# Gating token by token: one more DMA transpose, no transposes of y, and a new order on every engine

## The chip, the cores and the metric

The kernel runs on one core of one Trainium2 chip. The metric is the device time of one execution in microseconds (us). Its engines run side by side, each with its own queue of instructions taken in order: PE (TensorE, matmuls; its weight loads are listed as PEld), DVE (VectorE), ACT (ScalarE), POOL (GpSimd) and SP (SyncE), which here only issues DMAs. Engines meet at semaphores alone: an instruction may wait until another engine has counted up to a number.

## The reference

The input x is 2 sequences of 8192 tokens with 512 features, in float32. Two blocks follow one another, each added to its input after a layernorm:

```
n  = layernorm(x)
z  = sigmoid(n @ W_z + b_z)          # 512 columns: 256 "fast", 256 "slow"
h  = scan(1 - z, z * (n @ W_h + b_h))   # h[t] = (1-z[t])*h[t-1] + z[t]*ht[t], along the tokens
y  = sigmoid(h @ W_g + b_g) * h
t  = x + layernorm(y)
u  = layernorm(t) @ Hadamard(512)
q  = round(u / s) * s, s = max|u| / 7 of each token   # 4 bit levels
f  = q @ ternary(weight).T
out = t + layernorm(f)
```

The scan runs along the tokens, so it wants channels on the partitions and tokens along the free axis. The layernorms, the Hadamard product's scale and the output run over the features, so they want tokens on the partitions. Somewhere between the scan and the layernorm of y the data must be transposed.

## The kernel before

The tokens are cut into chunks of 512, taken from the two sequences in turn. A chunk has 4 *items*. For the first stages an item is a block of 128 output channels for all 512 tokens; for the later stages, and for x, it is a tile of 128 tokens with all 512 features. There are N = 128 items. The program is a software pipeline of *slots*: slot s runs each stage on item s + lag, and a table of lags at the head of the file (G = -4 for the gate product, SUM = -14 for the last sum, and so on) says which. Within a slot each engine's stages stand in an order written out by hand (the functions `slot` at the foot of each engine's block; `tail` has the order for the slots from 128 on, in which the last items are worked off). All slots are unrolled. Constants of the lags are the only "planner".

Products in near-float32 are made of three float16 passes: each operand is split into a high and a low half, and hi x hi, hi x lo and lo x hi are summed in one PSUM bank. With 4 blocks of the inner dimension this is 12 matmuls of 512 columns for each of the three products, z (bank Z), h (bank H) and gate (bank G), all issued by `three` (L1106).

What one item goes through, with the lines that issue it:

- x is loaded by DMA (L309), bn_stats (L985) and POOL's small operations (L472 to L483, with a power of -1/2 at L474) give mean and rstd; ACT normalises (L615) and makes the high half (L678), DVE the low half (L1004), a DMA transpose brings it to channels on partitions (L340).
- PE makes the z and h products. ACT takes the sigmoids z and 1 - z (L633, L639), DVE multiplies (L990) and scans (L997).
- The scan's result is split again (ACT L698, DVE L908). The gate product has W_g as the stationary operand, so its result has channels on the partitions, all 512 tokens along the free axis, and the bias is one number for each partition in the sigmoid's instruction (ACT L599). DVE multiplies gate and state (L932).
- PE transposes y back in float32, 4 blocks of 128x128 for one tile of 128 tokens (L1151, bank Y). DVE takes its statistics (L925) and makes t (L976) straight from that bank, with the sum of t beside it.
- ACT normalises t (L658). The 512 wide Hadamard transform is two butterfly steps on POOL (L491 to L501) and a 128x128 product on PE (L1192, L1193, bank K), with a split (L627, L942) and a DMA transpose (L350) between.
- DVE finds the largest level (L960) and its scale (L966, L971), ACT scales and rounds into float32 with a large constant added (L649), POOL subtracts the constant and narrows to bfloat16 (L508, L509), a DMA transposes (L360), and PE multiplies with the ternary weights (L1137, bank F, 4 matmuls). DVE scales it (L919), ACT takes the spread (L669) and normalises (L691), DVE adds (L913), SP stores (L315).

Bank F, bank G and the result buffers have one copy each in the steady slots; the x ring holds 32 tiles and is refilled with 1 MB, 4 tiles, in every fourth slot. In the tail from item 118 on (`wide`), the transposes of t and of the levels are done on PE, with copies by ACT, in place of the DMA.

## Time and profile before

| | |
|---|---|
| median of 3 runs | 1299.6 us (1299.54 to 1299.84) |
| the profiled execution's own time | 1299.3 us |
| its span in the trace | 1297.2 us, 24302 instructions |
| PE busy | 96% |
| DVE busy | 88% |
| ACT busy | 80% |
| POOL busy | 79% |
| DMA queue of SP (q1) | 50.0% of 16 engines |
| mean granted clock of TensorE | 0.996 |

The span runs from the first to the last instruction of the trace; the time of the execution holds 2.1 us more around it. The busy share is of the whole span: the opening (weights are loaded, scaled and split) and the tail pull it down. Matmuls overlap in the array, so the duration of one (0.38 us) is longer than the distance from one to the next; distances are what counts on PE.

### The profile page before, as it was taken

How to read it: one execution, taken by the hardware profiler on the slowest of the kernel's cores; microseconds unless marked ns; L12 is line 12 of the kernel's file. 1: busy time of each engine (PE TensorE's matmuls, PEld its weight loads, DVE VectorE, ACT ScalarE, POOL GpSimd, SP SyncE). 2: the span in 40 equal slices, each digit the busy share in tenths (PEclk: the TensorE clock that was granted, in tenths of full speed). 3: DMA queues.
4: the chain of work that ended last, by engine and by line, in shares of the span. 5: the costliest groups of instructions: out<-in, count | busy, mean ns of one | idle time of the engine just before them, and what ended most of it. 6: DMA issues, size and time to landing. Idle time of an engine off the chain costs nothing.

```text
span 1297.2 us, 24302 instructions
## 1 busy us (share of the span) xinstructions
PE 1244.0 (96%) x6648; PEld 631.7 (49%) x6769; DVE 1136.9 (88%) x2644; ACT 1042.2 (80%) x1846; POOL 1019.4 (79%) x2097
## 2 busy tenths in 40 slices
PE   3999999999999999999999999999999999999885
PEld 1445555555555555555555555555555555555442
DVE  6878989999998999999999899998999989998785
ACT  5657888888888888888888888888888888887776
POOL 1226888888888888888888888888888888888744
PEclk9999999999999999999999999999999999999998
DMA  8533455456556555655555555464564554434211
GB/s 250 132 100 77 97 128 130 107 116 139 124 131 134 123 107 122 135 130 126 139 119 102 130 127 138 119 135 116 111 136 119 138 127 99 102 89 94 64 45 65
DMA packets 363054, 153.20 MB, mean 118 GB/s; under 512 B 326684, under 2 KB 329128, under 8 KB 362920
## 3 DMA queue, kind: packets, MB, share of 16 engines
q1 hardware_dynamic: 360280, 148.50, 50.0%
q10 hardware_dynamic: 2640, 3.15, 0.7%
q8 instruction: 55, 0.90, 0.3%
q14 instruction: 79, 0.65, 0.2%
HBM read 38.08 MB, written 33.55 MB: 55 GB/s over the span
## 4 chain that ended last, share of the span: by engine, by line
PE 92%; issue 2%; ACT 2%; DMA 1%; DVE 1%; POOL 1%; SPq 0%; ACTq 0%; POOLq 0%; DVEq 0%
PE bankZ L1106 25%; PE bankG L1106 25%; PE bankH L1106 25%; PE bankF L1137 7%; PE bankY L1151 4%; PE bankK L1192 2%; PE bankK L1193 2%; DMA y<-in_W_zs 1%; DMA qT<-q 0%; ACT squares_out L669 0%; ACT squares_out L664 0%; DMA xT<-tT 0%; POOL rsqrt L474 0%; PE bankK L1189 0%; PE bankK L1188 0%
## 5 line engine op out<-in xcount | busy, mean ns | idle before, releaser
L1106 PE MATMUL bankZ<-xT,wz_hi 128*128 128x512 f16 x1024 | 305.7, 380 | 6.7 <-DMA xT<-tT 5.1
L1106 PE MATMUL bankH<-xT,wh_hi 128*128 128x512 f16 x1024 | 304.6, 379 | 0.0
L599 ACT ACTIVATE bankG<-bankG,raw_biases,inverse_scales 128x512 f32<-128x512 f32 x128 | 96.1, 751 | 150.1 <-PE bankG L1106 150.1
L1106 PE MATMUL bankG<-h_hi,wg_hi 128*128 128x512 f16 x512 | 194.1, 379 | 1.8 <-DVE h_lo L908 1.8
L1106 PE MATMUL bankZ<-xT,wz_lo 128*128 128x512 f16 x512 | 194.6, 380 | 0.0
L1106 PE MATMUL bankG<-h_hi,wg_lo 128*128 128x512 f16 x512 | 194.1, 379 | 0.0
L1106 PE MATMUL bankH<-xT,wh_lo 128*128 128x512 f16 x512 | 194.1, 379 | 0.0
L1106 PE MATMUL bankG<-h_lo,wg_hi 128*128 128x512 f16 x512 | 194.1, 379 | 0.0
L509 POOL TENSOR_SCALAR q<-q_plus_magic 128x512 bf16<-128x512 f32 x118 | 176.6, 1496 | 0.0
L1106 PEld LDWEIGHTS bankH<-xT,wh_hi 128*128 128x128 f16 x1024 | 100.1, 98 | 120.9 <-DVE h_scaled L997 0.5
L997 DVE TENSOR_TENSOR_SCAN h_scaled<-one_minus_z,h_scaled,bankH 128x512 f32<-128x512 f32 x120 | 152.1, 1267 | 0.6
L474 POOL TENSOR_TENSOR rsqrt<-var_eps,minus_half 128x4 f32<-128x4 f32 (+3 forms) x139 | 135.4, 974 | 10.9
L1106 PEld LDWEIGHTS bankZ<-xT,wz_hi 128*128 128x128 f16 x1024 | 100.2, 98 | 88.0 <-DVE wz_lo L816 5.5
L649 ACT ACTIVATE q_plus_magic<-bankK,magic,q_inverse 128x512 f32<-128x512 f32 x118 | 91.7, 777 | 59.8 <-DVE q_inverse L971 59.7
L919 DVE SCALAR_TENSOR_TENSOR bankF<-bankF,w_row 128x512 f32<-128x512 f32 x121 | 84.7, 700 | 53.9 <-PE bankF L1137 53.8
L960 DVE TENSOR_REDUCE absmax<-bankK 128x1 f32<-128x512 f32 x128 | 88.4, 690 | 37.0 <-PE bankK L1193 33.7
L1137 PE MATMUL bankF<-ternary,qT 128*128 128x512 bf16 x365 | 98.7, 379 | 12.3 <-ACT qT L684 4.1
L658 ACT ACTIVATE tn<-x_ring,minus_mean_rstd,rstd 128x512 f32<-128x512 f32 x128 | 104.0, 812 | 0.5 <-POOL minus_mean_rstd L483 0.4
L633 ACT ACTIVATE z<-bankZ,z_bias,z_scale 128x512 f32<-128x512 f32 x128 | 99.4, 777 | 5.1 <-PE bankZ L1106 5.1
L990 DVE SCALAR_TENSOR_TENSOR bankH<-bankH,h_bias,z 128x512 f32<-128x512 f32 x128 | 95.9, 749 | 8.5 <-PE bankH L1106 8.3
L639 ACT ACTIVATE one_minus_z<-bankZ,z_bias,z_scale 128x512 f32<-128x512 f32 x128 | 99.1, 774 | 0.0
L615 ACT ACTIVATE bankA<-x_ring,minus_mean_rstd,rstd 128x512 f32<-128x512 f32 x120 | 93.0, 775 | 2.5 <-POOL minus_mean_rstd L483 2.5
(179 smaller groups left out, 2960.5 us busy)
## 6 DMA issues: line engine op xcount, KB each, us to landing
x_ring<-in_x SPq DMA_DIRECT2D x32, 1024.0 KB, 5.7
out_dram<-x_ring SPq DMA_DIRECT2D x128, 256.0 KB, 2.2
xT<-x_split SPq DMA_TRANSPOSE x124, 3.2
tT<-t_split SPq DMA_TRANSPOSE x118, 3.1
qT<-q SPq DMA_TRANSPOSE x118, 2.5
raw_g<-in_W_g SPq DMA_DIRECT2D x1, 1024.0 KB, 6.1
x_ring<-in_weight ACTq DMA_DIRECT2D x1, 1024.0 KB, 5.4
y<-in_W_zf ACTq DMA_DIRECT2D x1, 512.0 KB, 7.5
```

Source lines behind the costliest of these rows:

```text
L474: gp.tensor_tensor(rt[:, cols_], ve[:, cols_], mhalf[:, cols_], ALU.pow).then_inc(pool, 1)
L509: gp.tensor_scalar(q16[:, :], qv[:, :], MAGIC, None, ALU.subtract).then_inc(q_ready, 1)
L599: nc.scalar.activation(pG[:, :], pG[:, :], ACT.Sigmoid, bias=raw_b[:, 2, b:b + 1], scale=inv[:, 2:3]).then_inc(gate_ready, 1)
L615: nc.scalar.activation(x_bank(k)[:, :], x_tile(k), ACT.Identity, bias=bias, scale=scale)\
L633: nc.scalar.activation(z_sb[:, :], pZ[:, :], ACT.Sigmoid, bias=z_bias[:, 0, b:b + 1], scale=z_scale[:, 0:1]).then_inc(z_ready, 1)
L639: nc.scalar.activation(a_sb[:, :], pZ[:, :], ACT.Sigmoid, bias=z_bias[:, 1, b:b + 1], scale=z_scale[:, 1:2]).then_inc(a_ready, 1)
L649: nc.scalar.activation(qv[:, :], pK[:, :], ACT.Identity, bias=(magic_bits if wide(k) else magic)[:, 0:1], scale=qi[:, kj:kj + 1]).then_inc ...
L658: nc.scalar.activation(tn[:, :], x_tile(k), ACT.Identity, bias=nb[:, bj, 2:3], scale=rs[:, bj, 2:3]).then_inc(tn_ready, 1)
L990: v.scalar_tensor_tensor(pH[:, :], pH[:, :], h_bias[:, b:b + 1], z_sb[:, :], ALU.add, ALU.mult).then_inc(zh_ready, 1)
L997: v.tensor_tensor_scan(hs[:, c, b, :], a_sb[:, :], pH[:, :], 0.0 if first else hs[:, c, b, D - 1:D], ALU.mult, ALU.add).then_inc(h_ready, 1)
L1106: last = nc.tensor.matmul(ps[:, :], *operands[n], start=n == 0, stop=n == 3 * NB - 1)
L1137: last = nc.tensor.matmul(f_bank(k)[:, :], qT[:, p, b * P:(b + 1) * P], tern[:, b, :], start=b == 0, stop=b == NB - 1)
```

## The change

The gate is computed token by token. The stationary operand of the gate product is now a 128-token block of the state's halves (kept in one buffer, `h_split`), and W_g moves, so the result has tokens on the partitions and 512 features along the free axis. What that brings with it:

- A fourth DMA transpose for each item: SP transposes the state's two halves, 128 x 1024 float16 (`state_transposed`, lag SD = -1). POOL adds the two transposed halves to a float32 state with tokens on the partitions (`state_joined`, lag SJ = -6), and DVE's `gated` multiplies with that.
- The gate's bias now runs along the free axis. It becomes a thirteenth pass of the gate product: a matmul of 512 columns with a stationary block of ones and a matrix of bias rows, made in the opening (a broadcast load of b_g and 10 DVE operations in slot 4).
- The 4 float32 transposes of y on PE, and bank Y's role in them, are gone. DVE's `y_stats` and `t_sum` read y from SBUF. Bank Y becomes a second bank of the gate product, bank T a second one of the ternary product.
- The levels are narrowed by ACT (`levels_narrowed`) instead of POOL. The levels' transposes stay with the DMA in the tail too.
- The ring is refilled tile by tile, 256 KB in every slot, behind each store, in place of 1 MB in every fourth.
- All lags are new, every engine's order in a slot is new, the gate product's passes are spread over the slot in three pieces, and the tail has its own lags for each stage (`due`).

The core of the diff:

```diff
-XS, XN, XH, XL, XD = 6, 4, 4, 4, 4
-G, GL, Y, YT, YS, T, TM, TV = -4, -4, -5, -8, -9, -9, -10, -10
+XS, XN, XH, XL, XD = 5, 5, 4, 4, 4
+G1, G2, G3, GL, Y, YS, T, TM, TV = -5, -5, -5, -6, -6, -6, -7, -8, -8
...
+            def state_transposed(k):
+                c, b = k % BODY // NB, k % NB
+                sp.wait_ge(h_lo_ready, k + 1)
+                if k >= 1:
+                    sp.wait_ge(hT_in, k * 16)
...
+                dst = hT[:, c, :, :, b * P:(b + 1) * P].rearrange("p h i t -> p (h i) t")
+                sp.dma_start_transpose(dst, h16[:, c, b, :, :].rearrange("p h d -> p (h d)")).then_inc(hT_in, 16)
...
+            def state_joined(k):
+                c, i = k % BODY // NB, k % NB
+                gp.wait_ge(hT_in, chunk_end(k) * 16)
+                if k >= 1:
+                    gp.wait_ge(y_ready, k)
...
+                gp.tensor_tensor(hj[:, :], hT[:, c, 0, i, :], hT[:, c, 1, i, :], ALU.add).then_inc(hj_ready, 1)
...
-            def levels_narrowed(k):
-                gp.wait_ge(qv_ready, k + 1)
-                if after(k, 1):
-                    gp.wait_ge(qT_in, k * 16)
-                gp.tensor_tensor(carrier[:, 4:5], magic[:, :], magic[:, :], ALU.mult)
-                gp.tensor_scalar(q16[:, :], qv[:, :], MAGIC, None, ALU.subtract).then_inc(q_ready, 1)
+            def levels_narrowed(k):
+                act.wait_ge(qv_ready, k + 1)
+                if k >= 1:
+                    act.wait_ge(qT_in, k * 16)
+                nc.scalar.activation(q16[:, :], qv[:, :], ACT.Copy, bias=-MAGIC).then_inc(q_ready, 1)
...
-                v.scalar_tensor_tensor(x_tile(k), y_bank(k)[:, :], rs[:, bj, 1:2], x_tile(k),
-                                       ALU.mult, ALU.add, accum_out=y_sum[:, 0, :]).then_inc(t_ready, 1)
+                v.scalar_tensor_tensor(x_tile(k), yb[:, k % 2, :], rs[:, (k - LY) % BODY, 1:2], x_tile(k),
+                                       ALU.mult, ALU.add, accum_out=y_sum[:, 0, :]).then_inc(t_ready, 1)
...
+                operands = [(w, m) for b in range(NB) for w, m in pairs(b)]
+                if bias is not None:
+                    operands.append((ones16[:, :], bias))
...
-            def y_transposed(k, kj):
...
-                    for b in range(NB):
-                        last = nc.tensor.transpose(y_bank(k)[:, b * P:(b + 1) * P],
-                                                   yb[:, c, b, i * P:(i + 1) * P], ident[:, :])
-                    last.then_inc(yT_ps, 1)
...
+            def refill(k):
...
+                sp.dma_start(ring[:, step % held, c, i, :], x_t[c, step + held, i, :, :]).then_inc(x_more, 16)
```

On PE, where one slot ends and the next begins. Before, the last gate passes, the ternary product, the transposes of y and the first z passes:

```order
L1106 MATMUL bankG<-h_hi,wg_hi 128x512
L1106 MATMUL bankG<-h_lo,wg_hi 128x512
L1106 MATMUL bankG<-h_hi,wg_lo 128x512
L1137 MATMUL bankF<-ternary,qT 128x512 x4
L1151 MATMUL bankY<-ident,y 128x128 x4
L1106 MATMUL bankZ<-xT,wz_hi 128x512 x2
L1106 MATMUL bankZ<-xT,wz_lo 128x512
```

Now, at the same place (bank Y is the gate product of an odd item, the ones are the stationary block of the bias pass):

```order
L1165 MATMUL bankH<-xT,wh_lo 128x512
L1165 MATMUL bankY<-wg_hi,h_split 128x512 x2
L1165 MATMUL bankY<-wg_lo,h_split 128x512
L1165 MATMUL bankY<-wg_hi,h_split 128x512
L1165 MATMUL bankY<-gate_bias_rows,ones16 128x512
L1212 MATMUL bankT<-ternary,qT 128x512 x4
L1165 MATMUL bankZ<-xT,wz_hi 128x512 x2
L1165 MATMUL bankZ<-xT,wz_lo 128x512
```

The four transposes are gone, one pass of 512 columns has come, and only the last five gate passes stand behind the h product; the other eight stand between z and h passes.

On DVE, the middle of a slot. Before, from the scan on:

```order
L997 SCALAR_TENSOR_TENSOR h_scaled<-one_minus_z,h_scaled,bankH 128x512
L919 SCALAR_TENSOR_TENSOR bankF,y_sums<-bankF,w_row 128x512
L925 BN_STATS bn_stats<-bankY 128x6
L953 MEMSET carrier 128x1
L955 BN_AGGR mean_var<-bn_stats 128x2 x2
L932 SCALAR_TENSOR_TENSOR y<-bankG,y_scale,h_scaled 128x512
L960 TENSOR_REDUCE absmax<-bankK 128x1
L1004 TENSOR_TENSOR x_split<-bankA,x_split 128x512
L908 SCALAR_TENSOR_TENSOR h_lo<-h_scaled,h_hi 128x512
```

Now (y and the joined state lie in the memory of `raw_g`):

```order
L1049 SCALAR_TENSOR_TENSOR h_scaled<-one_minus_z,h_scaled,bankH 128x512
L1001 MEMSET carrier 128x1
L1003 BN_AGGR mean_var<-bn_stats 128x2 x2
L1056 TENSOR_TENSOR x_split<-bankA,x_split 128x512
L961 TENSOR_TENSOR x_ring<-x_ring,ffn_normed 128x512
L956 SCALAR_TENSOR_TENSOR h_split<-h_scaled,h_split 128x512
L990 TENSOR_TENSOR t_split<-butterfly2,t_split 128x512
L981 SCALAR_TENSOR_TENSOR raw_g<-bankG,y_scale,raw_g 128x512
L1026 SCALAR_TENSOR_TENSOR x_ring,y_sums<-raw_g,rstd,x_ring 128x512
L1008 TENSOR_REDUCE absmax<-bankK 128x1
```

The last sum, the state's low half and t's low half now follow one another directly, and the sum for t, two places on, reads both of its operands from SBUF.

On POOL, the rest of a slot from the same small operation on. Before:

```order
L508 TENSOR_TENSOR carrier<-magic 128x1
L509 TENSOR_SCALAR q<-q_plus_magic 128x512
L447 TENSOR_TENSOR mean_var<-y_sums,one_over_d 128x1
L457 TENSOR_TENSOR q_inverse_sq<-q_inverse 128x1
L459 TENSOR_TENSOR eps<-q_inverse_sq,eps_had 128x1
L491 TENSOR_TENSOR butterfly1<-tn 128x256
```

Now:

```order
L473 TENSOR_TENSOR mean_var<-y_sums,one_over_d 128x1
L541 TENSOR_TENSOR raw_g<-hT 128x512
L483 TENSOR_TENSOR q_inverse_sq<-q_inverse 128x1
L485 TENSOR_TENSOR eps<-q_inverse_sq,eps_had 128x1
L520 TENSOR_TENSOR butterfly1<-tn 128x256
L521 TENSOR_TENSOR butterfly1<-tn 128x256
```

The narrowing (L509) is gone from POOL and the joining of the state's halves (L541) has come, behind t's mean.

## Rows read from the trace of the kernel before

**Rows 1.** The page: busy time of each engine, and the chain by engine.

```profile
PE 1244.0 (96%) x6648; PEld 631.7 (49%) x6769; DVE 1136.9 (88%) x2644; ACT 1042.2 (80%) x1846; POOL 1019.4 (79%) x2097
PE 92%; issue 2%; ACT 2%; DMA 1%; DVE 1%; POOL 1%; SPq 0%; ACTq 0%; POOLq 0%; DVEq 0%
```

**Rows 2.** Timeline of ACT (start, duration): the z sigmoid of items 0, 4, 5, 15, 127.

```profile
29.40 0.78 ACT L633 ACTIVATE z<-bankZ,z_bias,z_scale 128x512 f32<-128x512 f32 x1 [3.03 <-PE bankZ L1106]
...
53.44 0.77 ACT L633 ACTIVATE z<-bankZ,z_bias,z_scale 128x512 f32<-128x512 f32 x1
...
60.75 0.77 ACT L633 ACTIVATE z<-bankZ,z_bias,z_scale 128x512 f32<-128x512 f32 x1
...
147.83 0.77 ACT L633 ACTIVATE z<-bankZ,z_bias,z_scale 128x512 f32<-128x512 f32 x1
...
1212.96 0.78 ACT L633 ACTIVATE z<-bankZ,z_bias,z_scale 128x512 f32<-128x512 f32 x1 [0.42 <-PE bankZ L1106]
```

**Rows 3.** Busy time (and instructions) of each engine between the last two of those.

```profile
147.83:1212.96 1065.13, 1059.23 (x5710) 540.43 (x5821) 963.07 (x2222) 884.78 (x1561) 920.62 (x1793) 1.00 0.54 121
```

**Rows 4.** Timeline of PE in one slot.

```profile
602.39 0.22 PE L1192 MATMUL bankK<-hadamard,tT 128*128 128x128 f16 x1
...
602.84 0.38 PE L1106 MATMUL bankZ<-xT,wz_lo 128*128 128x512 f16 x1
...
606.29 0.38 PE L1106 MATMUL bankG<-h_hi,wg_hi 128*128 128x512 f16 x1
...
608.66 0.38 PE L1106 MATMUL bankG<-h_hi,wg_lo 128*128 128x512 f16 x1
...
609.74 0.60 PE L1151 MATMUL bankY<-ident,y 128*128 128x128 f32 x4
610.18 0.59 PE L1106 MATMUL bankZ<-xT,wz_hi 128*128 128x512 f16 x2
```

**Rows 5.** Who waited for whom from 300 to 1150 us: total, times, longest.

```profile
ACT bankG L599 <- PE bankG L1106: 92.7, 89, 1.1
...
ACT q_plus_magic L649 <- DVE q_inverse L971: 48.7, 90, 0.5
DVE bankF L919 <- PE bankF L1137: 37.3, 89, 0.4
DVE absmax L960 <- PE bankK L1193: 24.6, 83, 0.3
```

**Rows 6.** Groups by line and form from 300 to 1150 us: busy, mean ns.

```profile
L509 POOL TENSOR_SCALAR q<-q_plus_magic 128x512 bf16<-128x512 f32 x90 | 134.7, 1497 | 0.0
...
L492 POOL TENSOR_TENSOR butterfly<-tn 128x256 f32<-128x256 f32 x89 | 64.7, 727 | 0.0
...
L698 ACT ACTIVATE h_hi<-h_scaled 128x512 f16<-128x512 f32 x89 | 55.5, 624 | 0.0
```

**Rows 7.** Timeline of POOL and DVE at two places.

```profile
607.69 0.69 POOL L447 TENSOR_TENSOR mean_var<-y_sums,one_over_d 128x1 f32<-128x1 f32 x1
...
607.66 0.67 DVE L913 TENSOR_TENSOR x_ring<-x_ring,ffn_normed 128x512 f32<-128x512 f32 x1
608.26 1.26 DVE L997 TENSOR_TENSOR_SCAN h_scaled<-one_minus_z,h_scaled,bankH 128x512 f32<-128x512 f32 x1
...
683.44 1.50 POOL L509 TENSOR_SCALAR q<-q_plus_magic 128x512 bf16<-128x512 f32 x1
...
683.79 0.80 DVE L913 TENSOR_TENSOR x_ring<-x_ring,ffn_normed 128x512 f32<-128x512 f32 x1
...
684.90 0.19 POOL L447 TENSOR_TENSOR mean_var<-y_sums,one_over_d 128x1 f32<-128x1 f32 x1
```

**Rows 8.** DMA issues on the page: count, KB each, median us to landing.

```profile
x_ring<-in_x SPq DMA_DIRECT2D x32, 1024.0 KB, 5.7
out_dram<-x_ring SPq DMA_DIRECT2D x128, 256.0 KB, 2.2
xT<-x_split SPq DMA_TRANSPOSE x124, 3.2
```

**Rows 9.** Timeline of PE: the Hadamard products of item 116 and, its last pass, 127.

```profile
1219.24 0.22 PE L1192 MATMUL bankK<-hadamard,tT 128*128 128x128 f16 x1
...
1281.93 0.38 PE L1189 MATMUL bankK<-hadamard_all,tT 128*128 128x512 f16 x1
```

More of the change, by code:

```diff
@@ L407, in _ @@
             for s in range(FIRST, LAST + 1):
-                slot(s)
+                (tail if s >= N else slot)(s)
                 first_loads(s)
@@ new lines, in ffn, with t_transposed @@
+            def ffn(k):
+                pe.wait_ge(qT_in, k * 16 + 16)
+                if k >= 2:
+                    pe.wait_ge(fn_ready, k - 1)
+                for b in range(NB):
+                    last = nc.tensor.matmul(f_bank(k)[:, :], qT[:, k % 2, b * P:(b + 1) * P], tern[:, b, :],
+                                            start=b == 0, stop=b == NB - 1)
+                last.then_inc(f_ps, 1)
+            def t_transposed(k):
+                pe.wait_ge(tn_ready, k + 1)
+                if wide(k - 1):
+                    pe.wait_ge(tT_ready, k - WIDE)
+                else:
+                    pe.wait_ge(xs_ready, N)
+                transposes(pA, tn, tT_ps)
```

828 lines of the change are left out of this document (423 added, 405 removed).

## The prediction

> **What bounds the kernel now.** I read the page first. PE is busy 96% of the span and makes 92% of the chain that ended last; everything else has a few per cent [rows 1]. Next the timeline of ACT, for the pace: the z sigmoid comes once in a slot, so its starts give slot lengths. Items 15 and 127 are 1065.13 us apart, 112 slots of 9.51 us [rows 2]. So of the span 147.8 us are opening and first slots, 1065.1 are steady slots, and 84.2 are the last item's slot and the tail. The three must be priced apart. In the steady stretch the busy time for each slot is PE 9.46, DVE 8.60, POOL 8.22 and ACT 7.90 us, at full granted clock (1.00) with the DMA engines at 0.54 [rows 3]. The waits confirm the order: ACT, DVE and POOL wait for PE or for one another, and no PE row is among the large ones [rows 5]. So a slot is as long as PE's work in it, and a change of that work is paid or won in full, until the next engine is reached. The nearest is DVE: it waits 37.3 + 24.6 us in 89 slots for PE [rows 5], 0.69 each, so its queue alone would need about 8.8 us.
>
> **PE's part of the change.** Eleven gate passes lie between 606.29 and 608.66, 0.2155 us for a pass of 512 columns; the four transposes of y hold PE from 609.74 to 610.18, 0.44 us [rows 4]. They go, and one pass for the bias comes: 0.22 - 0.44 = -0.22 us a slot. The other 40 passes and the 8 Hadamard matmuls (602.39 to 602.84, 0.45 us [rows 4]) remain; that the gate's stationary and moving operands trade places leaves 12 passes of 512 columns. Cutting the gate into three pieces only shuffles passes. The new pitch is 9.51 - 0.22 = 9.29 us, and 112 slots win 25 us. I take this value, if the other engines hold it.
>
> **Do the others hold 9.29?** DVE has the same large operations as before and loses a memset: 8.8 us, 0.5 to spare. What changes is where y is read from; the steady rows of operations from SBUF and from PSUM lie within some hundredths, so I add nothing (bounds -0.1 to +0.1 us). ACT gains the narrowing, 512 columns from float32 to bfloat16. The nearest row is the state's high half, 0.62 us [rows 6]; operations on ACT overlap by about 0.1, so 7.90 + 0.52 to 0.62 = 8.4 to 8.5 us, 0.8 to spare. It hides while PE works; it would cost 0.6 if ACT were the bound. POOL loses the narrowing, 1.50 us, and the small one ahead of it, 0.19, and gains the joining of two float16 halves. The trace has no such operation. Two butterfly halves have as many elements and take 2 x 0.73 = 1.45 [rows 6]; I take this, with one half (0.73) and the double (2.9) as ends. 8.22 - 1.69 + 1.45 = 7.98 us, 1.3 to spare; at the upper end 9.43, and POOL would be the bound.
>
> Busy time is not all, for POOL stands in a loop with DVE: t's sum (DVE, 0.8 with its accumulator), mean, joining, the four butterfly halves, variance, power, rstd, and then the next t's sum, which waits for that rstd. In 7.98 us there are three small operations that wait for DVE, 0.5 us each by the row at 607.69 against 684.90 [rows 7]; without them POOL has 6.5, with DVE's 0.8 it is 7.3, and the pauses between small operations are at most POOL's idle time of before, 1.29. I take 8.2 us for the loop. So 1.1 us may be lost in it before the pitch of 9.29 is missed. This is the thinnest place.
>
> **The shared ports.** At 607.66 DVE starts the last sum, both inputs in SBUF; POOL's operation on a single column starts at 607.69 and takes 0.69, until just behind DVE's end, where at 684.90, with no such neighbour, it takes 0.19 [rows 7]. So an operation of DVE with two SBUF inputs holds POOL up. Before there are three in a slot (last sum, both low halves); now t's sum is a fourth, and the three stand in a row: 3 x 0.60 us (607.66 to 608.26 [rows 7]) in one piece. In the other direction, POOL's narrowing runs from 683.44 to 684.94; DVE's last sum starts in it at 683.79 and takes 0.80 instead of 0.67 [rows 7], so DVE lost 0.13 us at most and did not wait for POOL's end. Laying the slot out by hand from PE's start (DVE: ternary scale at 1.1, scan 1.7, three in a row from about 3.7, gated 5.6, t's sum 6.2; POOL: mean 7.0, joining to 8.7, first butterfly to 10.7, second to 12.8, which is 3.5 in the next slot, variance, power from 3.7), the power starts just before the three and takes cover in them, and t's sum gets its rstd at 5.7. It closes at 9.29, with 0.3 us at the tightest.
>
> The Trainium skill, "SBUF — State Buffer", section "SBUF: two separate sides", says that a DVE instruction with two SBUF inputs and a GpSimd instruction reading SBUF share a port pair, and that whichever starts first keeps it for its whole length. For POOL behind DVE the trace agrees. For DVE behind POOL the row of 0.80 us speaks against it (by the rule it would be about 1.8); but that neighbour has one tensor input, and the joining has two. What the rule would make of this kernel is the third rival.
>
> **DMA.** A fourth transpose, as large as xT's: landing 3.2 us after issue [rows 8]. The load is 0.54 of the DMA time for 640 KB transposed and 512 KB plain in a slot; 256 KB more, at the same rate, is 0.54 x 9.51 x 256/1152 = 1.1 us, and if the transposes hold all of it 2.1: share 0.67 to 0.78. Not the bound. hT's users come most of a slot later. xT's margin shrinks: SP now has the levels, the store and the refill ahead of it, so it goes out at about 5.4 and lands at 8.6, plus what the store and refill put before it; z's first pass of a new chunk, every fourth slot, wants it at 9.29 + 0.86 = 10.15. That is 1.5 us of cover, priced below.
>
> **First slots.** From z at 29.40 to z at 147.83 there are 15 slots [rows 2]. The gate starts a slot later, which takes 12 passes (2.6 us) out; Hadamard and ternary products start two and one slots earlier (2 x 0.45 + 0.86); no y transposes from slot 8 (7 x 0.44 = 3.1), a bias pass from slot 5 (10 x 0.22 = 2.2). In sum PE wins some 2 us. Against it: 10 DVE operations for the bias rows in slot 4, 0.35 to 0.68 each, 3.5 to 6.8 us. That slot took 60.75 - 53.44 = 7.3 us with a gate product in it; without one PE has 5.2 and DVE some 9. And a broadcast of 256 KB in the DMA-filled opening, up to 1 us. I take +2 us, bounds -2 and +6.
>
> **Tail.** PE's first tail slot starts at 1219.24 and the last Hadamard pass is at 1281.93 [rows 9]: 62.7 us, and 15.3 from there to the end of the span, 78.0 together. New: the tail's first slot has no gate or ternary product on PE, about 5 us of DVE work; five slots with a gate product hold 0.86 + 13 x 0.2155 + 0.44 + 1.72 = 5.8 us on PE, and with 0.6 of waits 6.4; four without, 4.8. That is 5 + 32 + 19 = 56; then 16 (the levels now go by DMA, about a microsecond more). 72 against 78: -6, of which I take -5; bounds -12 and +3.
>
> **Sum.** 1299.3 (the profiled execution) - 25 + 2 - 5 = 1271.3; the median is 0.3 above that execution: 1271.6. The measurement can tell about 0.2% of this kernel, 2.6 us.
>
> **Rivals.**
> 1. *Two of the three DVE operations stand in POOL's loop.* If the second butterfly ends 0.3 us later than laid out, the power no longer takes cover. 8.2 + 1.2 = 9.4 us, 0.11 more: +12, 1284. For: the three in a row. Against: the power needs no data of DVE while it runs.
> 2. *All three stand in it (slower).* The same place, with 1.8 us: 8.2 + 1.8 = 10.0, 0.71 x 112 = +80, 1351. It decides from 1.3 us on, where the pitch passes 9.51. A joining slower than 1.45 does the same at the same point: 2.9 us gives 9.65 or more.
> 3. *DVE waits for POOL's two-input operations.* One butterfly half (0.73) in front of the three: 8.8 + 0.73 = 9.53, +27, 1299: no change. Against: the row of 0.80.
> 4. *xT lands late.* If store and refill stand whole before it, at (5.7 - 2.2) x 256/768 = 1.2 us each [rows 8], it lands at 11.0, 0.85 late, every fourth slot: 0.21 x 112 = +24, 1296. With half of that in its way it is in time. I give the late part an average of half: 1284.
>
> **Chances.** Forecast 0.62; rival 1 0.10; rival 2 0.12; rival 3 0.06; rival 4 0.10. Faster by over 0.2%: 0.62 + 0.10 + 0.10 = 0.82; within: 0.06; slower: 0.12. The forecast's own range is 1262 to 1281, from the bounds of first slots and tail. With rivals 1 and 4 the range is 1262 to 1292, which leaves out 2 and 3, 0.18.
>
> **What would show it.** Right: z sigmoids 9.29 us apart with PE busy over 99% of the steady stretch; the bias pass 0.22; DVE idle about 0.5 and ACT about 0.8 a slot; the joining near 1.45; hT landing in about 3.2. Rival 1 or 2: PE waits for the h recurrence or for levels, DVE's t sum waits for POOL's rstd. Rival 3: the last sum or t's low half longer than 0.8. Rival 4: PE waits for xT in every fourth slot only. I would be wrong from the start if the pitch stayed at 9.5 with PE idle.

## The result and the profile after

The changed kernel takes 1289.7 us (median of 7 runs, 1287.4 to 1294.0), the kernel before 1299.6 beside it (7 runs, 1299.3 to 1300.5). The ratio is 0.993, with a 95% interval of 0.9915 to 0.9945: 9.9 us faster, where 28 were forecast. The profiled execution took 1289.3 us.

The page of after, its span and busy times, and its DMA queue of SP:

```profile
span 1287.5 us, 24206 instructions
...
PE 1227.4 (95%) x6345; PEld 583.2 (45%) x6345; DVE 1116.0 (87%) x2531; ACT 1088.5 (85%) x1964; POOL 900.4 (70%) x1973
...
q1 hardware_dynamic: 502176, 183.65, 66.4%
```

Against [rows 1], PE has 424 weight loads less, one for each matmul; what POOL gave up (1019 to 900 us) and ACT took on (1042 to 1089) shows in their busy times. The starts of the z sigmoid cut the span as [rows 2] did. Here items 0, 15 and 127, from the timeline of ACT (start, duration, what it waited for):

```profile
32.27 0.78 ACT L668 ACTIVATE z<-bankZ,z_bias,z_scale 128x512 f32<-128x512 f32 x1 [4.48 <-PE bankZ L1165]
...
154.44 0.77 ACT L668 ACTIVATE z<-bankZ,z_bias,z_scale 128x512 f32<-128x512 f32 x1
...
1196.39 0.78 ACT L668 ACTIVATE z<-bankZ,z_bias,z_scale 128x512 f32<-128x512 f32 x1
```

In this table (us) the span is cut at items 15 and 127; the last four columns are experiments below.

| stretch | before | forecast | after | e1 | e7 | e12 | e13 |
|---|---|---|---|---|---|---|---|
| start to item 15 | 147.8 | +2 | 154.4 (+6.6) | 153.9 | 148.9 | 149.0 | 148.0 |
| 112 steady slots | 1065.1 | -25 | 1042.0 (-23.2) | 1042.0 | 1041.3 | 1019.7 | 1021.2 |
| item 127 to the end | 84.2 | -5 | 91.1 (+6.9) | 72.7 | 73.4 | 81.0 | 74.6 |
| span | 1297.2 | | 1287.5 | 1268.6 | 1263.6 | 1249.7 | 1243.8 |

The steady slots gave what was forecast: 9.30 us each. Of what they won, 13.5 us were given back at the two ends: the tail came out 12 us worse than forecast, the first slots 4.6.

Two views of the steady stretch of after: the windows (stretch, length, busy of PE, PEld, DVE, ACT and POOL, granted clock, DMA share, GB/s), and the waits of over 40 us (who waits <- for whom: us in total, times, longest).

```profile
300.00:1150.00 850.00, 849.56 (x4476) 406.90 (x4475) 771.92 (x1739) 761.18 (x1373) 646.07 (x1370) 1.00 0.72 153
```

```profile
ACT q_plus_magic L682 <- DVE q_inverse L1019: 71.9, 90, 1.3
POOL mean_var L473 <- DVE x_ring L1026: 58.4, 90, 0.7
POOL mean_var L469 <- DVE bankT L967: 55.2, 46, 1.7
POOL mean_var L469 <- DVE bankF L967: 53.5, 46, 1.2
DVE bankH L1042 <- PE bankH L1165: 41.2, 91, 0.5
```

PE is busy 99.9% of the stretch; the others wait for one another or for PE, at places that cost nothing.

### The profile page after: what moved, and what is told of

Its sections match the earlier page's. It is cut to its first block, busy times and chain, and to the rows that moved or that the text cites. A ratio compares the mean times of both kernels' runs of the same rounds, so it can differ in the third digit from the quotient of the medians.

```text
span 1287.5 us, 24206 instructions
## 1 busy us (share of the span) xinstructions
PE 1227.4 (95%) x6345; PEld 583.2 (45%) x6345; DVE 1116.0 (87%) x2531; ACT 1088.5 (85%) x1964; POOL 900.4 (70%) x1973
## 4 chain that ended last, share of the span: by engine, by line
POOL 45%; issue 23%; PE 18%; ACT 4%; DMA 4%; SPq 3%; DVE 2%; POOLq 1%; ACTq 0%; DVEq 0%
POOL rsqrt L499 10%; POOL raw_g L541 7%; PE bankZ L1165 5%; PE bankH L1165 5%; POOL butterfly L520 5%; POOL butterfly L521 5%; POOL butterfly L529 4%; PE bankY L1165 3%; DMA tT<-t_split 2%; PE bankG L1165 2%; POOL rstd L501 2%; POOL minus_mean_rstd L508 2%; POOL mean_var L469 2%; POOL var_eps L497 2%; POOL minus_mean_rstd L512 1%
## 5 line engine op out<-in xcount | busy, mean ns | idle before, releaser
L1165 PE MATMUL bankZ<-xT,wz_hi 128*128 128x512 f16 x1024 | 326.9, 381 | 8.2 <-DMA xT<-tT 6.1
L499 POOL TENSOR_TENSOR rsqrt<-var_eps,minus_half 128x4 f32<-128x4 f32 (+3 forms) x137 | 185.1, 1351 | 10.7
L1165 PE MATMUL bankG<-wg_hi,h_split 128*128 128x512 f16 x512 | 163.2, 380 | 2.4 <-DVE h_split L956 2.4
L1165 PE MATMUL bankY<-wg_hi,h_split 128*128 128x512 f16 x512 | 162.7, 379 | 0.0
L1165 PEld LDWEIGHTS bankZ<-xT,wz_hi 128*128 128x128 f16 x1024 | 100.2, 98 | 131.3 <-issue 12.4
L541 POOL TENSOR_TENSOR raw_g<-hT 128x512 f32<-128x512 f16 x128 | 147.9, 1156 | 0.2 <-issue 0.2
L469 POOL TENSOR_TENSOR mean_var<-y_sums,one_over_d 128x1 f32<-128x1 f32 x128 | 28.0, 219 | 167.2 <-DVE bankF L967 84.5
L1165 PE MATMUL bankG<-wg_lo,h_split 128*128 128x512 f16 x256 | 97.2, 380 | 0.0
L1165 PE MATMUL bankY<-wg_lo,h_split 128*128 128x512 f16 x256 | 97.0, 379 | 0.0
L1026 DVE SCALAR_TENSOR_TENSOR x_ring<-raw_g,rstd,x_ring 128x512 f32<-128x512 f32 x128 | 94.5, 738 | 0.6 <-POOL rstd L501 0.4
L961 DVE TENSOR_TENSOR x_ring<-x_ring,ffn_normed 128x512 f32<-128x512 f32 x128 | 88.3, 690 | 5.4 <-ACT ffn_normed L729 5.4
```

The costliest lines, as they stand in the source:

```text
L499: gp.tensor_tensor(rt[:, cols_], ve[:, cols_], mhalf[:, cols_], ALU.pow).then_inc(pool, 1)
L541: gp.tensor_tensor(hj[:, :], hT[:, c, 0, i, :], hT[:, c, 1, i, :], ALU.add).then_inc(hj_ready, 1)
L961: v.tensor_tensor(x_tile(k), x_tile(k), fn[:, :], ALU.add).then_inc(out_ready, 1)
L1026: v.scalar_tensor_tensor(x_tile(k), yb[:, k % 2, :], rs[:, (k - LY) % BODY, 1:2], x_tile(k), ALU.mult, ALU.add, accum_out=y_sum[:, 0, :]). ...
L1165: last = nc.tensor.matmul(ps[:, :], *operands[n], start=n == 0, stop=n == len(operands) - 1)
```

## The tail: what the trace of after shows

One slot of the tail with a gate product, from the timeline of PE:

```profile
1216.61 0.38 PE L1238 MATMUL bankK<-hadamard_all,tT 128*128 128x512 f16 x1 [1.16 <-ACT q_plus_magic L682]
...
1218.33 1.03 PE L1212 MATMUL bankF<-ternary,qT 128*128 128x512 bf16 x4
...
1223.76 0.38 PE L1238 MATMUL bankK<-hadamard_all,tT 128*128 128x512 f16 x1 [1.17 <-ACT q_plus_magic L682]
```

The product into bank K is the Hadamard product, the one into bank F the ternary product. Hadamard products come every 7.16 us while there are gates (laid out: 6.4), and every 7.5 to 8.0 behind them (laid out: 4.8). DVE in the same slot, and ACT's levels:

```profile
1219.39 0.70 DVE L967 SCALAR_TENSOR_TENSOR bankF<-bankF,w_row 128x512 f32<-128x512 f32 x1 [2.39 <-PE bankF L1212]
...
1220.01 0.69 DVE L961 TENSOR_TENSOR x_ring<-x_ring,ffn_normed 128x512 f32<-128x512 f32 x1
1220.62 0.74 DVE L981 SCALAR_TENSOR_TENSOR raw_g<-bankG,y_scale,raw_g 128x512 f32<-128x512 f32 x1
1221.28 0.68 DVE L1008 TENSOR_REDUCE absmax<-bankK 128x1 f32<-128x512 f32 x1
1221.87 0.68 DVE L974 BATCH_NORM_STATS2 bn_stats<-raw_g 128x6 f32<-128x512 f32 x1
1222.47 0.13 DVE L1014 TENSOR_SCALAR q_scale<-absmax 128x1 f32<-128x1 f32 x1
1222.64 0.16 DVE L1019 RECIPROCAL q_inverse<-q_scale 128x1 f32<-128x1 f32 x1
1222.72 0.67 DVE L987 TENSOR_TENSOR tT<-bankA,tT 128x512 f16<-128x512 f32 x1
```

```profile
1222.84 0.78 ACT L682 ACTIVATE q_plus_magic<-bankK,magic,q_inverse 128x512 f32<-128x512 f32 x1 [0.80 <-DVE q_inverse L1019]
```

This is a loop: each slot can start only when the one before has gone round. PE issues the ternary product of the item before last only behind the Hadamard product (the tail's order has `due(s, FF, -13)` first, so it falls into the next slot). DVE's queue stands still for it, 2.39 us. Then all that DVE has before the next Hadamard product can start follows in one row, down to the inverse that the levels need (ACT) and the low half of tT. By starts: 1.72 (Hadamard) + 1.06 (ternary, to DVE's start) + 0.62 + 0.61 + 0.66 + 0.59 + 0.60 + 0.17 + 0.20 + 0.92 (levels, to PE's start) = 7.15. No engine is full: DVE is busy 26.7 of 40 us (1200 to 1240), PE 33.2.

Behind the gates the row is a longer one, and it does run through POOL and ACT. One slot of after from the timelines of DVE, ACT and PE:

```profile
1257.25 0.70 DVE L967 SCALAR_TENSOR_TENSOR bankT<-bankT,w_row 128x512 f32<-128x512 f32 x1 [3.35 <-PE bankT L1212]
...
1258.63 0.69 ACT L713 ACTIVATE squares_out<-bankT,mean_var 128x512 bf16<-128x512 f32 x1 [2.21 <-POOL mean_var L469]
...
1259.93 0.69 DVE L987 TENSOR_TENSOR tT<-bankA,tT 128x512 f16<-128x512 f32 x1 [0.40 <-ACT tT L657]
...
1260.72 0.59 PE L1238 MATMUL bankK<-hadamard_all,tT 128*128 128x512 f16 x1 [3.07 <-DVE tT L987]
```

DVE waits 3.35 us for the ternary product and scales it, POOL makes the mean, ACT squares and then makes the high half of tT, DVE the low half, and PE waits 3.07 us for that.

There a second thing joins: PE has little to do and its granted clock sinks.

```profile
1240.00:1270.00 30.00, 17.45 (x64) 7.63 (x63) 14.25 (x39) 18.09 (x34) 11.22 (x38) 0.83 0.18 53
```

That window of after has 0.83 on average: Hadamard passes are 0.43 us apart in part of it, where they are 0.215 apart at 1216.61.

## The experiments

Times are medians; the kernel before, run beside each, stayed between 1299.3 and 1299.9.

**e1: the ternary product ahead of the Hadamard product**, behind the gate passes, where it stood first in the next slot of PE's tail.

```diff
-                for k in due(s, FF, -13):
-                    ffn(k)
...
+                for k in due(s, FF, -12):
+                    ffn(k)
                 for k in due(s, HD, -10):
                     hadamard_product(k)
```

> After, with one change in PE's order of the tail: the ternary product of an item stands behind the last gate passes and just ahead of the Hadamard product, not first in the next slot. Theory (the tail's pitch is a loop: Hadamard product, ternary product queued behind it, DVE's row scaling, POOL's mean, ACT's ffn square, which stands in front of the levels of the next item, and the next Hadamard product): the Hadamard products come every 5.9 to 6.4 us while gates remain, not 7.16, and every 4.6 to 5.5 behind them, not 7.5 to 7.9; the tail is 8 to 14 us shorter, 1276 to 1282 us. Rival (the half clock, or the levels' way through the DMA queue, sets the tail's pace): at most 3 us, 1287 or more, and the Hadamard product then waits for something else than the levels by ACT.

Measured: 1270.4 us (1270.3 to 1271.2), 19.3 less than after. The timeline of PE and of DVE in e1, a slot with a gate:

```profile
1225.11 1.03 PE L1212 MATMUL bankF<-ternary,qT 128*128 128x512 bf16 x4
1225.98 0.38 PE L1238 MATMUL bankK<-hadamard_all,tT 128*128 128x512 f16 x1
...
1231.94 0.38 PE L1238 MATMUL bankK<-hadamard_all,tT 128*128 128x512 f16 x1
```

```profile
1226.18 0.70 DVE L967 SCALAR_TENSOR_TENSOR bankF<-bankF,w_row 128x512 f32<-128x512 f32 x1
...
1232.14 0.70 DVE L967 SCALAR_TENSOR_TENSOR bankT<-bankT,w_row 128x512 f32<-128x512 f32 x1 [0.35 <-PE bankT L1212]
```

The expectation was 1276 to 1282. The pitch is 5.97 us, which is PE's own work there (0.86 + 1.72 + 13 x 0.2155 + 0.5 = 5.9), and 4.3 to 5.6 behind the gates. The clock stays at 1.00 to 1260 us:

```profile
1240.00:1260.00 20.00, 12.19 (x56) 5.04 (x56) 11.66 (x34) 15.72 (x30) 11.21 (x43) 1.00 0.31 94
```

So the place of the ternary product costs the tail 18.4 us (91.1 - 72.7), more than the 8 to 14 expected. Part of that is the clock, which the mended order keeps up (e4 below), and 2.8 us are won behind the last Hadamard pass, which the expectation left out: 14.8 us from there to the end in place of 17.6. The loop is confirmed. That it runs through POOL and ACT, as the expectation has it, holds behind the gates alone; with gates, the rows of after above have ACT waiting 0.80 for DVE's inverse. The next runs were made for this.

**e5 and e6: the loop cut on ACT, and on DVE.** e5 moves ACT's `ffn_spread` behind the levels of the next slot, e6 moves DVE's scaling of the ternary product behind the inverse.

```diff
 ACT (e5)
+                for k in due(s, FV, -13):
+                    ffn_spread(k)
...
-                for k in due(s, FV, -12):
-                    ffn_spread(k)
 DVE (e6)
+                for k in due(s, FM, -13):
+                    ffn(k)
...
-                for k in due(s, FM, -12):
-                    ffn(k)
```

> After, with one change in ACT's order of the tail: the square of the ffn's spread stands behind the levels of the next item, not in front of the high half of tT and the levels. Theory 1 (the loop that gives the tail its 7.16 us runs from the ternary product through DVE's queue, in which scaling, last sum, gating, the largest of the Hadamard product, y's statistics and the inverse stand in one row ahead of the levels: 1.72 + 1.06 + 0.62 + 0.61 + 0.66 + 0.59 + 0.60 + 0.37 + 0.92 = 7.15): the pitch with gates stays at 7.16, behind them at most 0.5 a slot is won; 1286 to 1290. Theory 2 (the loop runs through POOL's mean and ACT's square, as was expected of the first run): 6.5 or less with gates, 1284 or less.

> After, with one change in DVE's order of the tail: the scaling of the ternary product stands at the start of the next slot, behind the inverse for the levels, so that the largest of the Hadamard product, y's statistics and the inverse no longer wait for the ternary product; PE's order is as in after. Theory 1 (DVE's queue closes the loop): pitch with gates 6.3 to 6.7, where the next arm closes (Hadamard 1.72, ternary 1.06, scaling 0.76, POOL's mean 0.5, ACT's square 0.7 and high half 0.6, levels 0.9: 6.3); the tail 4 to 7 us shorter, 1283 to 1286. Theory 2 (POOL and ACT close it): 7.1 to 7.2, no gain.

Measured: e5 1296.2, e6 1298.3 us, 6.5 and 8.5 more than after. Neither theory had this: the Hadamard products come every 7.4 to 9.7 us in e5, after a first step of 7.16, and every 7.6 to 8.8 in e6, after a first of 6.88. DVE in e5 and POOL in e5 say why:

```profile
1227.08 0.75 DVE L1026 SCALAR_TENSOR_TENSOR x_ring<-raw_g,rstd,x_ring 128x512 f32<-128x512 f32 x1 [2.56 <-POOL rstd L501]
```

```profile
1225.64 0.19 POOL L497 TENSOR_TENSOR var_eps<-mean_var,eps 128x3 f32<-128x3 f32 x1 [3.36 <-ACT squares_out L713]
```

POOL takes one power for the statistics of all stages. A later ffn square holds back y's rstd too, with it DVE's t sum, and with that DVE's whole queue. So these two moves closed another loop and don't say which arm was the longer in after. In e6 it is the chain scaling, POOL's mean, ACT's square and high half, DVE's low half: PE waits 2.10 for that half, as it does behind the gates of after. The clock sank earlier too (0.83 from 1220 to 1230 in e5, where after has 1.00), so the pitches of these two runs are not those of the loops alone.

**e10: the inverse early.** A cut of DVE's row that puts nothing off except y's statistics, gating and last sum by 0.9 us.

```diff
...
                 for k in due(s, FM, -12):
                     ffn(k)
+                for k in due(s, QM, -10):
+                    levels_max(k)
+                for k in [k for k in due(s, QL, -10) if k > N - 11]:
+                    levels_scale(k)
+                for k in [k for k in due(s, QI, -10) if k > N - 11]:
+                    levels_inverse(k)
                 for k in due(s, SUM, -13):
                     last_sum(k)
...
```

> After, with one change in DVE's order of the tail: the largest of the Hadamard product, its scale and its inverse stand right behind the scaling of the ternary product, ahead of the last sum, the gating and y's statistics; nothing is moved behind anything that POOL or ACT waits for, as it was in the two runs that came out slower. Theory 1 (the 7.16 us are the row of DVE's operations between the ternary product and the levels): 0.61 + 0.66 + 0.60 leave the loop, and the next arm (POOL's mean, ACT's square and high half, levels: 1.72 + 1.06 + 0.76 + 0.52 + 0.03 + 0.77 + 0.6 + 0.92 = 6.4) sets the pitch: 6.3 to 6.5 with gates; the tail 4 to 7 us shorter, 1283 to 1286. Theory 2 (that arm sets 7.16 already): no gain, 1288 or more.

Measured: 1286.8 us (1283.7 to 1287.9), between the two theories. The pitch with gates is 7.11, not 6.4:

```profile
1220.86 0.16 DVE L1019 RECIPROCAL q_inverse<-q_scale 128x1 f32<-128x1 f32 x1
...
1222.92 0.67 DVE L987 TENSOR_TENSOR tT<-bankA,tT 128x512 f16<-128x512 f32 x1
```

```profile
1223.65 0.39 PE L1241 MATMUL bankK<-hadamard_all,tT 128*128 128x512 f16 x1 [1.11 <-DVE tT L987]
```

The inverse is ready 1.7 us sooner behind the Hadamard product before it, and PE now waits for the low half of tT, which stands at the end of the same row of DVE. I had left it out of the expectation. In after it ends at 1223.39, 0.4 us before the Hadamard product starts: it was the next condition in line all along. The bound is DVE's queue between the ternary product and the Hadamard product as a whole; shortening one exit of it is worth 0.05 us, letting it start earlier (e1) is worth the pitch.

**e4: the clock.** Products that nobody reads, ahead of the Hadamard product: 4 passes in slots with gates, 14 behind them.

```diff
+                if N < s <= N + 9:
+                    pe.wait_ge(a_ready, N)
+                    for n in range(4 if s < N + 6 else 14):
+                        nc.tensor.matmul(pZ[:, :], had_all[:, 0, 0:P], had_all[:, n % NB, :], start=True, stop=True)
                 for k in due(s, HD, -10):
                     hadamard_product(k)
```

> After, with products on PE that nobody reads in the tail, just ahead of the Hadamard product where PE waits: 4 passes of 512 columns in the slots with gate passes, 14 behind them. Theory A (the tail's pace is the loop through the levels, and behind the gates the half clock makes the Hadamard product 3.4 us long in place of 1.7 and the transposes longer): granted clock 1.00 to the end, pitch still 7.16 with gates, 6.0 to 6.8 behind them; 3 to 6 us less, 1284 to 1286. Theory B (the clock costs nothing, since what PE waits for is late anyway): within 1.5 us of after.

Measured: 1286.8 us (1284.3 to 1287.0), 2.9 less, where theory A had 3 to 6. The window in which after has 0.83:

```profile
1240.00:1270.00 30.00, 25.79 (x123) 11.56 (x120) 16.54 (x47) 19.18 (x35) 13.37 (x46) 1.00 0.19 53
```

The pitch with gates stays at 7.16, behind them it is 6.3 to 7.1 in place of 7.5 to 8.0, and from item 127's sigmoid to the end it is 87.7 us, 3.4 less than in after. That is one profile of each. Other runs below that keep after's order of the tail have 89.4 to 92.3 us there (e2, e3, e8, e9), so the clock is worth 2 to 5 of the 18.4 us. The end behind the last Hadamard pass stays at 17.6 us in e4; the 2.8 that e1 wins there are the order's.

**e2: no bias set up.** The load of b_g and DVE's ten operations in the fifth slot are gone; the rows stay zero, so the gate's bias is left out, and the thirteenth pass stays.

```diff
-                if s == 4:
-                    ve_.wait_ge(got_grow, 16)
-                    link(v.tensor_scalar(g_row[:, :], g_row[:, :], power[:, 2:3], XSCALE * HSHIFT, ALU.mult, ALU.mult))
...
```

> After without the load of the gate's bias over all partitions (256 KB) and without DVE's ten operations that make its three rows in the fifth slot; the bias rows stay zero, so the gate's bias is left out, and the thirteenth pass remains. Theory (the 6.6 us by which item 15's z sigmoid came later than before are the load in the opening, and the ten operations with the wait and the slower clock behind them): item 0's z sigmoid at 29.4 to 30.5 us, not 32.3; item 15's at 148 to 150, not 154.4; in all 4 to 6 us less, 1284 to 1286 us. Rival (the new order of the first slots itself costs it): item 15's z sigmoid within 2 us of 154.4, 1288 us or more.

Measured: 1282.6 us (1281.6 to 1284.9), 7.1 less, where 4 to 6 were expected. The profiles are 5.8 us apart: item 15 comes 3.9 us sooner than in after (150.5), and 1.5 are in the tail, where the clock's episodes differ (0.89 from 1240 to 1270, 0.83 in after). The first and last of the ten operations in after, and what stood behind them:

```profile
55.62 0.46 DVE L927 TENSOR_SCALAR butterfly<-butterfly,scale_powers 128x512 f32<-128x512 f32 x1
...
59.97 0.29 DVE L932 COPY gate_bias_rows<-tn 1x512 bf16<-1x512 bf16 x1
...
61.07 0.68 DVE L956 SCALAR_TENSOR_TENSOR h_split<-h_scaled,h_split 128x512 f16<-128x512 f32 x1
```

```profile
61.81 0.39 PE L1165 MATMUL bankG<-wg_hi,h_split 128*128 128x512 f16 x1 [2.42 <-DVE h_split L956]
```

They take 4.6 us, the state's low half stands behind them, and PE's first gate pass waits for it. That slot (z of item 4 to z of item 5) is 9.59 us in after and 5.30 in e2: 4.3 us. The trace of after divides them. From the z pass at 59.01 to the gate pass at 61.81 PE loses 2.6 us. Then its clock is down: the ten passes from 62.03 to 65.88 take 3.85 us in place of 2.16, 1.7 more.

```profile
60.00:70.00 10.00, 8.19 (x31) 3.40 (x32) 8.97 (x21) 3.83 (x7) 3.65 (x15) 0.83 0.31 61
```

In e2, PE is busy throughout these ten microseconds at a clock of 1.00. That the 4.3 us lie so near DVE's 4.6 is chance: part is wait, part is clock.

Item 0 is not sooner in e2: 32.6 against 32.3. The next run asks for the opening.

**before_again: is the opening longer at all?**

> The kernel before once more, for its first slots: its z sigmoid of item 0 came at 29.4 us, and in nine profiles with the opening of after or close to it at 30.65 to 33.7. If the opening as such takes as long in both and only the execution differs, this profile has it at 30.5 or later; if the change made the opening longer, again at 29 to 30.

```profile
29.98 0.78 ACT L633 ACTIVATE z<-bankZ,z_bias,z_scale 128x512 f32<-128x512 f32 x1 [3.68 <-PE bankZ L1106]
```

Item 0 is at 29.98, and at 29.40 in the profile of before. Nine profiles with after's opening have it at 29.96 to 33.70, with 31.6 in the middle. One is as early as before, so the change need not cost it; eight are later, by some 2 us in the middle. The chain of the opening shows at which places after loses its 2.9 us. The first DMA of that chain in before, then in after (start, length):

```profile
1.23 10.46 DMA y<-in_W_zs
```

```profile
1.25 11.86 DMA hT<-in_W_zs
```

The weights W_zs land 1.4 us later. SP's issue of the first two transposes of x takes 5.03 us in place of 3.94, and the twelve z passes of item 0 take 4.65 in place of 4.24: 1.4 + 1.1 + 0.4 = 2.9. All profiles with the load of b_g have the weights later than before (11.1 to 12.4 us, before 10.4 and 10.5). In e2, without the load, they take 10.9, which speaks for the load as one cause; but that profile lost it again at SP, where the issue varies from run to run. Why it varies is not found.

So after's +6.6 us are 4.3 in the fifth slot, shown by e2, and 2.9 ahead of item 0, with the place known and the cause open; 0.5 was won in the other slots.

**e7: both mendings.** e1's order, and the bias rows made otherwise: the three bfloat16 pieces are split off the unscaled row in the opening, where DVE waited 4.4 us for PE, and two operations that scale by powers of two remain in the fifth slot.

```diff
...
                 if s == 4:
...
+                    link(v.tensor_scalar(g_bias[:, :], g_bias[:, :], power[:, 2:3], XSCALE * HSHIFT, ALU.mult, ALU.mult))
+                    v.tensor_scalar(g_bias[:, :], g_bias[:, :], power[:, 1:2], None, ALU.mult).then_inc(bias_rows, 1)
```

> After with the ternary product of the tail ahead of the Hadamard product, as in the first run, and with the bias rows made otherwise: the three bfloat16 pieces are split off the unscaled row in the opening, while DVE waits for PE (4.4 us of idle at 11.7), and only two operations that scale them by powers of two stay in the fifth slot. Theory (the ten operations there cost 4.3 us, as the run without them showed): the fifth slot is 5.3 to 6.3 us in place of 9.6, and the whole 3 to 4.5 us less than the first run: 1266 to 1267.5. Rival (the time comes back in a later slot, or eight operations in the opening delay the weights): within 1.5 us of 1270.4.

Measured: 1265.7 us (1265.1 to 1266.8), ratio 0.9738 (0.9724 to 0.9753), a little under the expected range. The fifth slot takes 5.30 us. Adding the early inverse to it:

> The run with both mendings (ternary product ahead of the Hadamard product in the tail, bias rows split in the opening), and the inverse for the levels early in DVE's order of the tail. With gates PE's own work already sets 5.97 us, so nothing is won there; behind the gates, where the Hadamard product waits 0.3 to 0.9 us for tT or the levels, up to 0.6 us in three or four slots: 1263.5 to 1266.

Measured: 1266.6 us (1266.1 to 1267.1): nothing won, against the expectation.

**e3, e8, e9: how much room the steady slots have.** e3 leaves out the bias pass, and so the gate's bias. e8 has POOL join the halves twice, e9 has DVE make the state's low half twice.

```diff
 PE (e3)
-                three(gate_bank(k), of_state(k), g_ps, passes, g_bias[:, :])
+                three(gate_bank(k), of_state(k), g_ps, slice(passes.start, min(passes.stop, 3 * NB)))
 POOL (e8)
+                gp.tensor_tensor(spare[:, :], hT[:, c, 0, i, :], hT[:, c, 1, i, :], ALU.add)
 DVE (e9)
+                v.scalar_tensor_tensor(spare[:, :], hs[:, c, b, :], HSHIFT, h16[:, c, b, 0, :],
+                                       ALU.mult, ALU.subtract)
```

> After without the thirteenth gate pass, the one for the bias; the work that makes the bias rows stays, and the gate's bias is left out. Theory (PE alone bounds the steady stretch, and the other engines have some 0.3 us of room): pitch 9.09 us, 112 slots win 24 us, 1265 us with the tail as it is. Rival (the loop of POOL and DVE, or DVE, is already at its end at 9.29): pitch 9.2 or more, at most 10 us, and PE waits in each slot for the levels, xT or the h recurrence.

> After with POOL's joining of the two halves done twice in each slot, the first time into a place that nobody reads: 1.16 us more for POOL. Theory of the prediction (POOL's loop with DVE needs 8.2 us, less 0.3 since the joining takes 1.16 and not 1.45: 7.9): 7.9 + 1.16 = 9.06, under the pitch of 9.29, so the pitch stays at 9.29 to 9.32 and the time within 4 us of after. Rival (the loop is nearer to its end than laid out, some of DVE's operations with two inputs in SBUF already stand in it): pitch 9.5 to 10.4, 25 to 120 us more.

> After with DVE's low half of the state made twice in each slot, the first time into a place that nobody reads: 0.68 us more for DVE, both inputs in SBUF. By the prediction's figure (DVE's queue needs 8.8 us) the slot becomes 8.8 + 0.68 - 0.08 of overlap = 9.4 us: pitch 9.35 to 9.5, 112 slots add 7 to 24 us, and PE waits for DVE. If the time lost to PE's 9.29 is under 1 us, DVE needs less than 8.7; if it is over 30 us, DVE was at its end already.

Measured: e3 1263.8, e8 1289.2, e9 1289.6 us. The windows of e3, e8 and e9, one each:

```profile
300.00:1150.00 850.00, 848.91 (x4484) 407.00 (x4483) 788.05 (x1771) 771.13 (x1399) 662.28 (x1401) 1.00 0.73 156
```

```profile
300.00:1150.00 850.00, 849.49 (x4476) 406.95 (x4474) 771.81 (x1739) 760.35 (x1372) 745.90 (x1462) 1.00 0.72 153
```

```profile
300.00:1150.00 850.00, 849.34 (x4481) 407.11 (x4479) 817.42 (x1826) 768.38 (x1370) 685.36 (x1370) 1.00 0.73 153
```

Without the pass the pitch is (1169.62 - 151.00) / 112 = 9.09 us and PE is still full. With 1.16 us more on POOL it is 9.29, and with 0.68 more on DVE 9.31, against 9.30. POOL's loop thus has over a microsecond of room, as forecast; DVE has more than the 0.5 us that the prediction gave it, and e9's expectation fell.

**e12 and e13: the bias from DVE.** Since DVE has the room and PE has none, DVE adds the scaled bias to the gate's bank ahead of the sigmoid, on top of e7. e12 has it so throughout; in e13 the five gates of the tail keep PE's pass.

```diff
+            def gate_biased(k):
+                ve_.wait_ge(g_ps, k + 1)
+                v.tensor_tensor(gate_bank(k)[:, :], gate_bank(k)[:, :], g_row[:, :], ALU.add).then_inc(bias_rows, 1)
...
-                three(gate_bank(k), of_state(k), g_ps, passes, g_bias[:, :])
+                three(gate_bank(k), of_state(k), g_ps, passes, g_bias[:, :] if k >= N - 5 else None)
```

> The run with both mendings, and the gate's bias given by DVE instead of PE: no thirteenth pass; DVE adds the scaled bias, held over all partitions as 128x512 float32, onto the gate's bank in PSUM ahead of ACT's sigmoid, 0.68 us more for DVE in a slot; no bfloat16 pieces are needed. PE alone would give 9.09 us, as the run without the pass had. DVE's queue: 8.44 us of busy time in a slot of after, 8.94 with the operation made twice, at which the pitch held 9.29. Theory 1 (DVE needs no more than its busy time and 0.1 us): pitch 9.09 to 9.15, 16 to 23 us less than 1265.7: 1243 to 1250. Theory 2 (a wait of 0.2 us or more for PE and ACT in each slot stands in DVE's queue beside its busy time, as the 8.8 of the prediction had it): 9.3 to 9.5, no gain or up to 25 us more, with PE waiting for DVE.

> As the run before it in the steady slots (DVE adds the gate's bias, PE has no thirteenth pass), but the five gate products of the tail take the bias from PE's pass again. The run before had pitch 9.10 and 81.0 us from item 127's z sigmoid to the end of the span, where the run with PE's pass throughout had 73.4. Theory (in the tail the order of DVE is what the Hadamard product waits for, so 0.68 us more of DVE in five or six slots cost the 7.6 us, and PE's 0.22 is cheap there): 73 to 75.5 us from item 127's z sigmoid to the end, 1245 to 1249. Rival (the tail is longer because the steady slots end closer to DVE's limit, whatever the tail's order): 78 us or more, 1251 or more.

Measured: e12 1253.5 us (1251.0 to 1255.0); e13 1245.1 us (1244.4 to 1246.2), ratio 0.9579 (0.9566 to 0.9592), the fastest of all: 54.8 us under before, 44.7 under after. The steady window of e13, and a wait in the tail of e12 (1180 to 1215):

```profile
300.00:1150.00 850.00, 843.26 (x4409) 405.55 (x4470) 831.66 (x1858) 773.37 (x1396) 659.03 (x1398) 1.00 0.74 155
```

```profile
ACT bankY L633 <- DVE bankY L969: 5.6, 3, 2.4
```

The pitch is 9.10 in e12 and 9.12 in e13, with DVE busy 98% of the time and PE 99%. e12 had the expected pitch but missed the expected total (1243 to 1250) by its tail: it took 81.0 us, and its gate sigmoids waited up to 2.4 us for DVE. With PE's pass there it is 74.6. Here too the work and the order on DVE set the tail; the clock has a part in it (0.83 from 1210 to 1220 in e12, 1.00 in e13).

## Why the prediction was off, point by point

- **Forecast, direction and bound**: right. PE bounds the steady stretch before and after, and work on PE is paid in full: 9.51 - 0.22 = 9.29 was forecast, 9.30 measured, and e3 gives the single pass 0.21. This is the mechanism, not only the number. The 112 slots won 23.2 us, 25 were forecast; 0.02 us a slot is the difference.
- **"Tail. [...] -5; bounds -12 and +3"**: this step failed. Measured +6.9, outside its bounds. The layout (5 + 5 x 6.4 + 4 x 4.8 + 16) summed PE's work and took the waits of the old tail over. It was not read from the new order that the ternary product stands behind the Hadamard product in PE's tail, and what DVE has queued behind the scaling of that product. The 5 of the first slot and the 6.4 are 7.16, the 4.8 is 7.5 to 8.0, and the 16 behind the last Hadamard pass is 17.6 (1287.5 - 1269.9). With the one line moved (e1) they are 6.27 and 5.97, 4.3 to 5.6, and 14.8, and the tail is -11.5, near the term's lower bound. A lower clock behind the gates was no term of the layout either; it is worth 2 to 5 us.
- **"First slots. [...] +2, bounds -2 and +6"**: +6.6 measured, just outside its bounds. The ten operations were priced right on DVE (3.5 to 6.8 us in the text, 4.6 measured), and the slot came out near the 9 us in the text, at 9.59. But 1.7 of its 4.3 us are passes at the lower clock, which was no term: the fit is partly luck. Wrong was the 2 us that PE was to win in the slots around: without the ten operations (e2) item 15 comes 117.9 us behind item 0, against 118.4 before, so 0.5. The count of PE's work was off, as the traces of before_again and e2 show between these two starts: 125 gate passes for 132, 7 fewer and not 12; 16 ternary matmuls for 8, 8 more and not 4; one Hadamard product more, not two. With 3.1 us less of transposes and 2.2 more of bias passes, -1.5 + 1.7 + 0.45 - 3.1 + 2.2 is -0.2. And item 0 came 2.9 us later, where up to 1 was allowed for the opening; the cause is open. 4.3 - 0.5 + 2.9 = 6.7.
- **Do the others hold 9.29**: yes. The joining takes 1.156 us, not 1.45. The power takes 1.48 us, since it runs behind DVE's three operations, as laid out. DVE's 8.8 was too high by the waits counted in it: busy is 8.45 us a slot in after, 8.95 in e9 at an unchanged pitch, 8.9 in e13 at 9.12. The small gaps in DVE's queue that are neither busy time nor a listed wait (0.2 us a slot in before) are not all need.
- **DMA**: hT lands in 3.3 us (3.2 forecast), the share is 0.72 (0.67 to 0.78). PE's loads wait for xT 6 times in 850 us, 2.5 us in all: rival 4 did not happen.
- **Rivals 1 and 2**: not seen; e8 shows that POOL's loop would have borne 1.16 us more.
- **Rival 3**: from 300 to 1150 us its place did not occur. No last sum, no low half of the state or of t and no t's sum starts inside a joining there, and only one starts inside a butterfly half, 0.08 us before its end, and takes 0.68. But its reason was better than the prediction had it; see below.

The sum with the measured terms: 1299.3 - 23.2 + 6.6 + 6.9 = 1289.6, the profiled execution took 1289.3.

## What to carry to other kernels

Price the opening and the tail from the new order of every queue, not from the old waits: follow, on the engine that waits, all that is queued behind the waiting instruction up to the next thing that the bounding engine needs. A product that another engine's in-order queue waits for goes ahead of one that nobody needs at once, even if both are ready. And once an engine is shown to be alone at its limit, look for work of its kind that a neighbour can do: taking 0.21 us from PE was worth 21 us here (e7 to e13), and the 0.68 us that it added to DVE cost next to nothing in the steady slots (9.12 us, where e3 without either has 9.09). In the tail, where DVE was in the loop, the same 0.68 us were dear (81.0 us in e12, 74.6 in e13).
